# Routing in two slots, three last groups, and spread fills in a graph layer with routed experts

## The diff under test

Groups of four tiles are routed in two slots, steps 1 to 18 in the first and 19 to 27 in the second, where they had 9, 9 and 9 in three slots. The last eight tiles are grouped 3, 3, 2 where they were 2, 2, 2, 2. `routes_early`, which puts single routing steps between other operations early in a slot, now serves groups of every size, but not in the second slot of a group whose exponentials are taken in that slot. The store of the prepared W1 (2,056 KB) is issued by SyncE among its loads of inputs (at k = 18) where GpSimd issued it at its k = 2. ScalarE's fills are one per tile where they were two. GpSimd's 14 fills are one behind each of its first 14 output tiles, where they were two bursts of seven before the first.

```diff
--- before.py
+++ after.py
@@ -38,7 +38,7 @@
 
 
 NORM_GROUPS = [1, 1, 2] + 7 * [4]
-ROUTE_GROUPS = [1, 1, 2] + 5 * [4] + 4 * [2]
+ROUTE_GROUPS = [1, 1, 2] + 5 * [4] + [3, 3, 2]
 SIZES = sorted(set(ROUTE_GROUPS))
 MOST = 4 * G
 STATS_AHEAD = 9
@@ -53,7 +53,9 @@
 DEG = 3
 ROUTE = 27
 
-SHARES = {1: [27], 2: [18, 27], 3: [9, 18, 27], 4: [9, 18, 27, 27]}
+SHARES = {1: [27], 2: [18, 27], 3: [18, 27, 27], 4: [9, 18, 27, 27]}
+
+FAST = [j for j, n in enumerate(ROUTE_GROUPS) if n == 4]
 
 
 SP_FILLS = 3
@@ -124,7 +126,8 @@
         n, i = ROUTE_GROUPS[own], k - ROUTE_FIRST[own]
     else:
         n, i = 1, 0
-    return j, 1 + (SHARES[n][i - 1] if i else 0), 1 + SHARES[n][i]
+    shares = [18, 27, 27, 27] if j in FAST and n == 4 else SHARES[n]
+    return j, 1 + (shares[i - 1] if i else 0), 1 + shares[i]
 
 
 def takes_powers(k):
@@ -424,6 +427,10 @@
                 load_x(k)
                 load_adj(k - X_RING + ADJ_RING)
 
+                if k == X_RING + 6:
+                    sp.wait_ge(w1_hi_ready, 1)
+                    sp.wait_ge(w1_lo_ready, 1)
+                    sp.dma_start(w1_dram.rearrange("e h c -> h e c"), w1_block[:].bitcast(F32)).then_inc(w1_stored, 16)
                 if k == X_RING + 4:
                     for c in range(HC):
                         sp.dma_start(w2_all[:, c].rearrange("h (e d) -> h e d", d=P),
@@ -535,9 +542,6 @@
                         pool.wait_ge(w1_in, 3 * 16)
                         nc.gpsimd.tensor_tensor(w1_block[:, :, H:2 * H], w1_raw[:], w1_block[:, :, 0:H].bitcast(F32),
                                                 ALU.subtract).then_inc(w1_lo_ready, 1)
-                        pool.wait_ge(w1_lo_ready, 1)
-                        pool.dma_start(w1_dram.rearrange("e h c -> h e c"), w1_block[:].bitcast(F32))\
-                            .then_inc(w1_stored, 16)
                     if k == EARLY // G - 4:
                         pool.wait_ge(w1_stored, 16)
                         nc.gpsimd.iota(pay_late[:, :, TOKEN].bitcast(I32), [[P, GRAPHS - EARLY]], base=EARLY * P,
@@ -552,15 +556,10 @@
                                                 None, bounds_check=NP * REGION - 1, oob_is_err=False)\
                             .then_inc(scattered, 16)
 
-
             pool.wait_ge(fill_ready, 1)
-            pool.wait_ge(rows_in[1], 16)
-            for first_p in range(ACT_FILLS, NP, 7):
-                _, at = nc.values_load_multi_w_load_instructions(
-                    fill_row[0:1, first_p:first_p + 7], engines=[mybir.EngineType.Pool],
-                    min_val=0, max_val=NP * REGION - SLOTS)
-                for i in range(7):
-                    fill(pool, at[i], first_p + i)
+            pool.wait_ge(plan_consts, 1)
+            _, fill_at = nc.values_load_multi_w_load_instructions(
+                fill_row[0:1, ACT_FILLS:], engines=[mybir.EngineType.Pool], min_val=0, max_val=NP * REGION - SLOTS)
 
             for t in range(PTILES):
                 pool.wait_ge(result_ready, t + 1)
@@ -568,6 +567,8 @@
                     pool.indirect_dma_start(out_rows, bass.IndirectOffsetOnAxis(out_at[:, t % OUT_RING, s:s + 1], 0),
                                             result[:, t % OUT_RING, s], None, bounds_check=TOKENS - 1,
                                             oob_is_err=False).then_inc(out_stored[t % OUT_RING], 16)
+                if ACT_FILLS + t < NP:
+                    fill(pool, fill_at[t], ACT_FILLS + t)
 
         @block.scalar
         def _(act):
@@ -695,8 +696,8 @@
                 if 0 <= t + 1 < PTILES:
                     gelu(t + 1, 0)
                     gelu(t + 1, 1)
-                for p in range(SP_FILLS + 7 + 2 * t, min(SP_FILLS + 9 + 2 * t, ACT_FILLS)):
-                    fill(act, fill_at[p - SP_FILLS], p)
+                if SP_FILLS + 5 + t < ACT_FILLS:
+                    fill(act, fill_at[5 + t], SP_FILLS + 5 + t)
 
         @block.vector
         def _(dve):
@@ -974,7 +975,7 @@
 
                 def routes_early(count):
 
-                    if second_dev is None and routed is not None and ROUTE_GROUPS[routed] == 4:
+                    if second_dev is None and not (step > 18 and takes_powers(k) == routed):
                         routes(count)
 
                 degrees(k, 1)
```

## The computation

```python
x = x + gnn(layernorm(x), adj, W_msg, W_upd, bias)      # x: 128 graphs x 128 nodes x 128 features
x = x + ffn(layernorm(x), gate_w, gate_b, W1, b1, W2, b2)

def gnn(x, adj, W_msg, W_upd, bias):
    h = einsum('bnf,fu->bnu', x, W_msg)
    deg = sum(adj, axis=1)
    messages = where(deg > 0, einsum('bij,biu->bju', adj, h) / maximum(deg, 1), 0)
    return relu(x @ W_upd + messages + bias)

def ffn(x, ...):                                        # 16384 tokens, 8 experts, hidden 256
    probs = softmax(x @ gate_w + gate_b)
    top2_vals, top2_idx = top_k(probs, 2)               # each token is weighted over its two best experts
    for e in range(8):
        acc += weight_of[e] * (gelu(x @ W1[e] + b1[e]) @ W2[e] + b2[e])
    return acc
```

## Where the time went without the edit

| what | value |
|---|---|
| median of three runs | 602.2 us |
| the profiled execution's own time | 597.99 us |
| its span | 596.4 us |
| VectorE busy | 512.1 us, 86% of the span |
| TensorE matmuls busy | 499.9 us, 84% |
| ScalarE busy | 333.0 us, 56% |
| GpSimd busy | 331.7 us, 56% |
| stretch 165.85 to 186.94 us: VectorE busy, GpSimd busy | 19.93 us, 16.21 us |
| stretch 186.94 to 251.97 us: VectorE busy, GpSimd busy | 48.31 us, 47.85 us (48 scatters) |
| stretch 251.97 to 283.89 us: VectorE busy, DMA share, GB/s | 17.21 us, 0.85, 241 |
| stretch 283.89 to 330 us: TensorE busy, DMA share, GB/s | 45.71 us of 46.11, 0.76, 224 |

### Its profile

The page is one execution under the profiler, slowest core; times in us unless marked ns, Lnnn a source line. Parts: engine busy times, 40 slices in busy tenths (PEclk is TensorE's granted clock), DMA queues, the critical chain, the costliest instruction groups (busy, mean ns, idle before and its releaser), DMA issues.

```text
span 596.4 us, 15636 instructions
## 1 busy us (share of the span) xinstructions
PE 499.9 (84%) x3810; PEld 464.1 (78%) x3810; DVE 512.1 (86%) x2186; ACT 333.0 (56%) x814; POOL 331.7 (56%) x373
## 2 busy tenths in 40 slices
PE   4768788888888862058999999999999999999992
PEld 2657677677767651058999999999999999999992
DVE  5899999999999998146889899899989999999892
ACT  4947688777785721034555555555555555555550
POOL 3026135676767777525555555555555555655554
PEclk9987999999997975569999999999999999999997
DMA  8936744444211112669877777877777777777720
GB/s 235 258 106 191 227 134 116 135 134 154 69 47 51 56 52 74 186 181 286 258 211 202 208 216 214 237 235 226 218 229 223 232 223 211 232 217 210 202 79 1
DMA packets 92392, 104.00 MB, mean 174 GB/s; under 512 B 14035, under 2 KB 63725, under 8 KB 92304
## 3 DMA queue, kind: packets, MB, share of 16 engines
q1 hardware_dynamic: 79024, 80.13, 47.9%
q0 software_dynamic: 11120, 21.17, 10.6%
q10 hardware_dynamic: 2160, 1.70, 1.0%
HBM read 79.90 MB, written 26.56 MB: 179 GB/s over the span
## 4 chain that ended last, share of the span: by engine, by line
DVE 70%; issue 14%; DVEq 4%; POOL 3%; DMA 3%; SPq 2%; PE 1%; ACT 1%; POOLq 0%; ACTq 0%
DVE with_low L1123 8%; DVE xn L1115 8%; DVE plus_low L1143 7%; DVE with_both L1128 7%; DVE pre L783 6%; DVE xt_lo L1107 5%; DVE st L800 4%; DVE st L720 4%; DVE pay_early L791 2%; POOL scratch L551 2%; DVE result L1148 2%; DVEq L1128 2%; DMA pay_c<-scratch 2%; DVE pay_late L791 1%; DVE rest L883 1%
## 5 line engine op out<-in xcount | busy, mean ns | idle before, releaser
L568 POOL DMA_INDIRECT out<-result,out_at x182 | 182.9, 1005 | 130.3 <-DVE result L1148 94.4
L1290 PE MATMUL ps_y<-w_all,gel 128*128 x1456 | 177.0, 275 | 0.0
L1290 PEld LDWEIGHTS ps_y<-w_all,gel 128*128 128x128 f32 x1456 | 170.0, 192 | 0.0
L688 ACT ACTIVATE gel<-ps_hid,w_s 128x256 f32<-128x256 f32 x364 | 143.0, 475 | 32.0 <-PE ps_hid L1281 31.7
L551 POOL DMA_INDIRECT scratch<-pay_early,rows_at x80 | 83.0, 1037 | 92.1 <-issue 51.1
L681 ACT ACTIVATE xt_hi<-ps_xt 128x256 fp32r<-128x256 f32 x91 | 35.0, 385 | 141.3 <-PE ps_xt L1267 141.1
L1279 PE MATMUL ps_hid<-xt_hi,w_s 128*128 128x256 f32 x364 | 110.6, 304 | 0.0
L1280 PE MATMUL ps_hid<-xt_lo,w_s 128*128 128x256 f32 x364 | 102.7, 282 | 0.0
L1281 PE MATMUL ps_hid<-xt_hi,w_s 128*128 128x256 f32 x364 | 102.6, 282 | 0.0
L1128 DVE SCALAR_TENSOR_TENSOR with_both<-b_rows,pay_c,with_low 128x128 f32<-128x128 f32 x182 | 56.0, 349 | 26.0 <-DVE with_low L1123 26.0
L1115 DVE TENSOR_SCALAR xn<-pay_c 128x128 f32<-128x128 f32 x182 | 54.2, 341 | 20.0 <-DMA pay_c<-scratch 20.0
(11 more groups left out here) (169 smaller groups left out, 719.4 us busy)
## 6 DMA issues: line engine op xcount, KB each, us to landing
w_s<-w_dram SPq DMA_DIRECT2D x182, 257.0 KB
pay_c<-scratch SPq DMA_DIRECT2D x91, 133.0 KB, 2.3
xs<-in_x SPq DMA_DIRECT2D x32, 256.0 KB, 3.8
adjs<-in_adj SPq DMA_DIRECT2D x32, 256.0 KB, 4.2
out<-result,out_at POOLq DMA_INDIRECT x182
w_dram<-w_block POOLq DMA_DIRECT2D x1, 2056.0 KB, 9.5
scratch<-zeros POOLq DMA_DIRECT2D x14, 133.0 KB, 5.6
scratch<-zeros ACTq DMA_DIRECT2D x11, 133.0 KB, 3.8
```

The costliest lines, as they stand in the source:

```text
L568: pool.indirect_dma_start(out_rows, bass.IndirectOffsetOnAxis(out_at[:, t % OUT_RING, s:s + 1], 0), result[:, t % OUT_RING, s], None, boun ...
L688: last = nc.scalar.activation(gel[:, t % 2, HC * i + c], ps_hid[:, t % 2, i, c], ACT.Gelu, bias=bias[:, c:c + 1])
L1290: last = nc.tensor.matmul(ps_y[t % 2][:, s, i], gel[:, t % 2, HC * i + c, s * P:s * P + P], w2_all[:, c, bass.ds(e * P, P)], start=c == 0, ...
```

## Forecast, written ahead of the run

The prediction took GpSimd's scatters to bound the first stage's end, VectorE's waits for rows the second's start, then TensorE at 3.5 us per tile. 602.2 + 1 - 4 = 599.2; it forecast 599.0 us, range 594.5 to 603.5.

## Measured

New time over old: 1.018, so slower.

The changed kernel takes 611.92 us (median of six runs, 608.26 to 613.13), the kernel before 601.67 us in the same comparison. The ratio is 1.018, with a 95% interval of 1.0154 to 1.0206: slower by 1.8%, where 599.0 us had been forecast.

The account below looks back on a forecast made before the run.

Parts of the forecast that it names:

- The end of the first stage is bound by GpSimd's scatters, so VectorE's extra cost, 0.85 us a group, hardly shows: End of first stage: GpSimd's scatters bind; those of tiles 20 to 23 start at 187 to 189 us; estimate plus 1 us.
- Six or seven steps lose their partner, 0.13 us each: VectorE's routing in four groups: steps without filler cost 0.13 us more each, 3.4 us, early steps giving back about 0.8.
- The group is ready one slot sooner, near 160 us: First stage: two-slot routing readies a group about 5.9 us sooner; scatters of 165.85 could start near 160, a capped gain.
- Slots of 18 steps starve TensorE and the bare ones (without routing steps) can't catch up, 1.5 us in each of five groups, 606 us: Strongest way to slower: TensorE and ScalarE starve, 1.5 us in each of five groups, about 606 us; slower had chance 0.11.
- W1's store leaves GpSimd where it had slack, worth nothing: Moving W1's store off GpSimd was claimed to be worth nothing, since GpSimd had slack there.
- Three groups leave VectorE ahead at the end: End of first stage: grouping by three saves VectorE time, GpSimd's 48 scatters stay; reason to lean slightly below 599.2 us.
- Spreading the fills ends VectorE's waits for rows, minus 4 us: Start of second stage: spread fills bring a row load from 7.36 to near 3 us; estimate minus 4 us.

## Afterwards

### Why the prediction was wrong

**The main cause is the two-slot routing in the first stage.** With only that part undone the changed kernel took 596.12 us, a ratio of 0.9925 to the kernel before, where the whole change has 1.018. A period of four slots, in which one group of four tiles is routed, went from 23.7 to 27.5 us, 3.8 us more. Two things make it up. With TensorE kept busy by useless transposes behind the packed slot, which does 18 of the 27 routing steps, its granted clock is 1.00 and the period is 26.1 us: 1.4 of the 3.8 us are TensorE's clock. The other 2.4 us stay at full clock: some 1.8 are operations on VectorE that no longer have an independent one beside them, the rest are its waits for TensorE (0.4) and ScalarE (0.2).

**"The end of the first stage is bound by GpSimd's scatters, so VectorE's extra cost, 0.85 us a group, hardly shows": this is the step that failed.** The prediction let VectorE fall behind by 3.4 minus 0.8 us and concluded that the scatters of the fifth group of four (tiles 20 to 23) would start at 187 to 189 us instead of 186.94, plus 1 us at the end. They started at 203.04, after 4.68 us of waiting for VectorE, and the last one at 268.68 instead of 251.00. VectorE's last routing step of that group, in the kernel before and then in the changed one:

```profile
184.67 0.17 DVE L957 TENSOR_TENSOR pay_late<-weight,moved 128x16 f32<-128x16 f32 x1
```

```profile
202.00 0.18 DVE L958 TENSOR_TENSOR pay_late<-weight,moved 128x16 f32<-128x16 f32 x1
```

Where GpSimd waits for this step, its scatters start 1.0 us behind it (164.87 and 165.85 us). So VectorE was ahead by only 1.3 us at 186.94. With 2.6 us more the scatters would have started at about 188.3 (an estimate from these rows), as forecast; but the step came 17.3 us later. What was wrong is the size of VectorE's cost, 3.8 us in each period instead of 0.85, and that TensorE's lowered clock stood in the sum at nothing. In the kernel before, GpSimd had waited for VectorE at the start of three groups of four in a row, 2.34, 2.34 and 2.11 us, so its 16 scatters of 21 us were only just shorter than VectorE's period of 23.7. With a period of 27.5 us it waited 6.27, 6.27, 6.03 and 4.68 us. The scatters from 186.94 us on waited for nobody in the kernel before, but they had only 1.3 us in hand.

**"Six or seven steps lose their partner, 0.13 us each": right in kind, mis-sized.** The routing steps cost 1.06 us more a period, where the forecast was 0.85. Left out was that they had been the partners of the degree and message operations too: those cost 0.66 us more in the changed kernel. About half of that comes with the change's new rule, which keeps early routing steps out of the second slot, and no run tried that rule alone. An interleaving hides the delay of both sides, so taking it away costs on both.

**"The group is ready one slot sooner, near 160 us": the slot was gained and lost again.** One slot is about 6 us. A slot with a lowered clock (0.74 from 66 to 75 us) took 2.9 of it and the first packed slot 3.2, so the first group of four started its scatters at 94.94 against 94.71 us. The next three each added 3.8: 4.0 us late (122.46 against 118.42), then 7.8 and 11.6. The fifth group was routed in two slots before as well, so for it no slot was gained: its last routing step came 17.3 us late, and its scatters, which had 1.3 us in hand, 16.1 us.

**"Slots of 18 steps starve TensorE and the bare ones (without routing steps) can't catch up, 1.5 us in each of five groups, 606 us": this named way to slower is part of what happened.** Slower was given 11 chances in 100. Four groups and not five went from three slots to two. TensorE was starved, but starving and clock together are less than half of the 3.8 us a period; the larger part, the partners lost on VectorE, is not in this step. And it left out the clock: behind the packed slot TensorE waited 2.16 us, the granted clock of the next 6.3 us was 0.57, and products that take 0.96 us took 1.71. With waits of no more than 1.20 us it had kept to 1.00 throughout a period of the kernel before. The Trainium skill, "TensorE: Matmul & The Clock Gate", in its part on the clock gate, says that the throttled state is the default and that activity releases it, with only the half and the full rate as levels. By that rule a TensorE that waits more costs more than its idle time, and the trace agrees: with 21 useless transposes more behind each packed slot, the clock stayed at 1.00 and a period was 1.4 us shorter. Behind the fifth packed slot of the changed kernel, though, the clock stayed at 1.00 without them, after a wait of 2.05 us.

**"W1's store leaves GpSimd where it had slack, worth nothing": not tried alone.** With the store on SyncE, the two-slot routing undone and all else as changed, the kernel was as fast as the kernel before with the fills alone (596.12 and 595.87 us, ratios 0.9925 and 0.9929 with intervals of some 0.3 to 0.5% to either side), so no large cost of it is seen.

**"Three groups leave VectorE ahead at the end": it did not help.** With three-slot routing and the last tiles in groups of 3, 3 and 2 the last scatter started at 254.8, 3.8 us later than before, since GpSimd waited 4.48 us for the second group of three with 20 scatters still to do. In the measured time it doesn't stand out, as that kernel took 596.12 us and the kernel before with the spread fills alone 595.87.

**"Spreading the fills ends VectorE's waits for rows, minus 4 us": right.** With this part alone the kernel took 595.87 us against 599.58, a ratio of 0.9929, and the waits of 2.44 and 1.58 us were gone. VectorE's waits for rows after the change, in 41 us from the last scatter on:

```profile
DVE xn L1116 <- DMA pay_c<-scratch: 18.2, 1, 18.2
```

So the sum in the traces is: 13.9 us later from the two-slot routing (268.7 us at the last scatter, against 254.8 without it), 3.8 us later from the regrouping, and 5 us back in the second stage (its last result 329.4 us after the last scatter, against 334.4). Another 2.5 us went after the last result, and were not traced to a cause: 13.9 + 3.8 - 5.0 - 2.5 is 10.2, the difference of the spans.

### What to carry to other kernels

Before work is packed into fewer rounds of a software pipeline, add up what the round then asks of every engine: TensorE, which stood idle beside the packed work, lost its clock as well as the time behind four of five packed rounds, and the lighter rounds then ran at its slower pace. Count the partners on both sides of an interleaving, because each hides the other's delay. And an engine that "waits for nobody" late in a stage may have little in hand (1.3 us here): compare its work in one period with the period before you call it the bound.

### What the runs showed of the hardware

A single wait does not tell whether TensorE's clock falls. At 45.05 us TensorE had waited 2.31 us in the traces of the kernel before and of the changed one alike; the next products for `ps_agg` took 1.86 us in the first and 1.06 us in the second. In the 4 us in front of that wait it had also waited 0.86 us in the first and 0.29 in the second. At 61.24 the order was the reverse (0.66 and 1.11 us for four transposes, after waits of 3.23 and 4.81 us), and there the changed kernel lost 2.9 us in one slot to the lower clock. So a single such drop may land elsewhere in another kernel, while the drops behind the packed slots came four times out of five. What sets the two cases apart was not tried.

One operation of VectorE stood still while GpSimd did a subtraction of W1. VectorE's row and GpSimd's row of the kernel before at that time:

```profile
53.66 4.73 DVE L883 SCALAR_TENSOR_TENSOR rest<-first,below 128x64 f32<-128x64 f32 x1
```

```profile
54.09 4.20 POOL L536 TENSOR_TENSOR w_block<-w_raw,w_block 128x2048 fp32r<-128x2048 f32 x1
```

An operation of 64 elements a partition that takes 0.22 or 0.23 us elsewhere in this trace took 4.73 us and ended 0.1 us after GpSimd's. It did so in the traces of all six kernels (4.71 to 4.73 us). That GpSimd is the cause is argued from the times; no run leaves the subtraction out. The Trainium skill, "GPSIMD Engine Reference", in its specifications, says that GpSimd shares its SBUF interfaces with VectorE, with contention for VectorE instructions with two SBUF inputs; this one has two, and the trace agrees.
